# One unread projection matmul in each sub-slot of a masked cross attention's loop, and more buffers for its exponentials and query copies

### Which function is being tuned?

```python
def _L1_xattn_ref(query, key, value, mask, Wq, bq, Wk, bk, Wv, bv, Wo, bo):
    B, T, D, H = (2, 256, 128, 16)
    DK = D // H
    q = _split_heads(query @ Wq.T + bq)
    k = _split_heads(key @ Wk.T + bk)
    v = _split_heads(value @ Wv.T + bv)
    scores = jnp.einsum('bhtd,bhsd->bhts', q, k) * (1.0 / np.sqrt(DK))
    scores = jnp.where(mask[:, None, None, :], scores, -jnp.inf)
    attn = jax.nn.softmax(scores, axis=-1)
    out = jnp.einsum('bhts,bhsd->bhtd', attn, v)
    return out.transpose(0, 2, 1, 3).reshape(query.shape[0], -1, D) @ Wo.T + bo
...
x = _layernorm(x + _L1_xattn_ref(x, ctx_1024, ctx_1024, mask_BxS2_bk0, ...), axis=-1)
```

### What does the change do?

Each `q4_scores` from the eighth on is preceded by one matmul of a full 128 by 128 weight with 512 columns; it writes the PSUM banks that the scores then overwrite. The exponentials get 12 slots in place of 8, the query copies 4 in place of 2. All four query copies run before the first exponential, where the fourth ran after the fourth exponential, and three of the four `q_split` come later in VectorE's order.

```diff
--- before.py
+++ after.py
@@ -687,14 +687,15 @@
         early.close()
 
 
+        PS4 = 12
         Qrh = sb("q4_w_hi", [128, 4 * D], F32R, stack=late4)
         Qrl = sb("q4_w_lo", [128, 4 * D], F32R, stack=late4)
-        xq = sg[:]
-        rq = sb("q4_rounded", [128, 2, T], F32R, stack=late4)
+        xq = [sg[:, 0, :], sg[:, 1, :], h1[:, 0, :], h1[:, 1, :]]
+        rq = sb("q4_rounded", [128, 4, T], F32R, stack=late4)
         Yq = sb("q4_packed", [128, 4, T], F32R, stack=late4)
         Qx = sb("q4_packed_with_max", [128, 4, T], F32R, stack=late4)
         mxt = sb("max4", [128, 2, 2, 128], stack=late4)
-        P4 = sb("exp4", [128, 8, 2 * S], stack=late4)
+        P4 = sb("exp4", [128, PS4, 2 * S], stack=late4)
         OS = sb("attended4_T_raw", [128, T], stack=late4)
         rs4 = sb("sums4_inverse", [128, TT, 4], stack=late4)
         att4 = sb("attended4", [128, TT, D], stack=late4)
@@ -1344,6 +1345,9 @@
                 pe.wait_ge(s_qy, t + 1)
             if m >= 2:
                 pe.wait_ge(s_xm, m - 1)
+            if m >= 7:
+                for a in range(1):
+                    pe.matmul(psum[:, 2 * (m % 2) + a, :], Qrh[:, 0:D], xh[:], start=True, stop=True)
             q = slice(b * S + i * 128, b * S + i * 128 + 128)
             for a in range(2):
                 r = slice((2 * pair + a) * HROWS, (2 * pair + a) * HROWS + HROWS)
@@ -1390,7 +1394,7 @@
                     pe.wait_ge(s_xc, t)
             for j in range(4):
                 ins = pe.matmul(psum[j * HROWS:j * HROWS + VW, 6, b * S:b * S + S], Vx[:, 4 * b + 2 * pair + a, 4 * t + j, :],
-                                P4[:, (4 * g + j) % 8, a * S:a * S + S], start=g % 4 == 0 and a == 0,
+                                P4[:, (4 * g + j) % PS4, a * S:a * S + S], start=g % 4 == 0 and a == 0,
                                 stop=g % 4 == 3 and a == 1, skip_group_check=True)
             if a == 1:
                 ins.then_inc(s_xp, 1)
@@ -1453,25 +1457,21 @@
 
             def q_copy(t):
                 act.wait_ge(s_qp, t + 1)
-                if t >= 2:
-                    act.wait_ge(s_qy, t - 1)
                 b = at["qb"][:, t:t + 1]
-                act.activation(xq[:, t % 2, :], psum[:, QBANK[t], :], ACT.Identity, bias=b)
-                act.activation(rq[:, t % 2, :], psum[:, QBANK[t], :], ACT.Identity, bias=b).then_inc(s_qe, 1)
+                act.activation(xq[t], psum[:, QBANK[t], :], ACT.Identity, bias=b)
+                act.activation(rq[:, t, :], psum[:, QBANK[t], :], ACT.Identity, bias=b).then_inc(s_qe, 1)
 
             def o_copy(t):
                 act.wait_ge(s_xp, 4 * t + 4)
                 act.activation(OS[:], psum[:, 6, :], ACT.Copy).then_inc(s_xc, 1)
 
-            for t in range(3):
+            for t in range(4):
                 q_copy(t)
             for n in range(8 * STEPS):
                 act.wait_ge(s_ST, n + 1)
-                if n >= 8:
-                    act.wait_ge(s_xp, n // 4 - 1)
-                act.activation(P4[:, n % 8, :], psum[:, 4 + n % 2, :], ACT.Exp, scale=SCALE4).then_inc(s_xe, 1)
-                if n == 3:
-                    q_copy(3)
+                if n >= PS4:
+                    act.wait_ge(s_xp, (n - PS4) // 4 + 1)
+                act.activation(P4[:, n % PS4, :], psum[:, 4 + n % 2, :], ACT.Exp, scale=SCALE4).then_inc(s_xe, 1)
                 if n % 16 == 3 and n > 16:
                     o_copy(n // 16 - 1)
             o_copy(3)
@@ -1485,8 +1485,8 @@
             def q_split(t):
 
                 dve.wait_ge(s_qe, t + 1)
-                dve.scalar_tensor_tensor(Yq[:, t, :], rq[:, t % 2, :].bitcast(F32), at["sel"][:, SEL_LO_Q:SEL_LO_Q + 1],
-                                         xq[:, t % 2, :], ALU.mult, ALU.add).then_inc(s_qy, 1)
+                dve.scalar_tensor_tensor(Yq[:, t, :], rq[:, t, :].bitcast(F32), at["sel"][:, SEL_LO_Q:SEL_LO_Q + 1],
+                                         xq[t], ALU.mult, ALU.add).then_inc(s_qy, 1)
 
             def maxima(m):
 
@@ -1517,13 +1517,14 @@
             q_split(0)
             for m in range(4):
                 maxima(m)
-            q_split(1)
             put_max(0)
             maxima(4)
-            q_split(2)
+            q_split(1)
             for m in range(5, 4 * STEPS):
                 maxima(m)
-                if m == 5:
+                if m == 11:
+                    q_split(2)
+                if m == 19:
                     q_split(3)
                 if m % 4 == 0:
                     put_max(m // 4 - 1)
```

### What did one profiled run look like?

How to read it: one execution, slowest core, us unless ns; L and a number is a source line. 1 busy time by engine, 2 the same in 40 slices (tenths; PEclk the granted TensorE clock), 3 DMA queues, 4 the chain that set the end, 5 groups by cost and what they waited for, 6 DMA issues and landing times.

```text
span 453.6 us, 6235 instructions
## 1 busy us (share of the span) xinstructions
PE 387.7 (85%) x2116; PEld 287.6 (63%) x2116; DVE 239.4 (53%) x459; ACT 210.4 (46%) x449; POOL 99.5 (22%) x115
## 2 busy tenths in 40 slices
PE   5898786999999867799999769588989886899993
PEld 4457463768888545689998655333334333698993
DVE  2759359798888736466664434844544301501114
ACT  2167335677777435266664303433333342444430
POOL 2050074494444121111130010000000000433320
PEclk9899959799999959699999967755555558699998
DMA  8500030133433001000000002000000000013200
GB/s 238 199 1 1 0 77 18 46 93 116 116 116 127 2 0 35 0 19 20 17 17 1 0 0 94 0 0 1 1 1 0 1 0 1 23 48 93 86 30 23
DMA packets 10083, 18.87 MB, mean 42 GB/s; under 512 B 1096, under 2 KB 3024, under 8 KB 9936
## 3 DMA queue, kind: packets, MB, share of 16 engines
q1 hardware_dynamic: 10064, 18.61, 13.5%
HBM read 18.35 MB, written 0.26 MB: 41 GB/s over the span
## 4 chain that ended last, share of the span: by engine, by line
PE 68%; DVE 11%; ACT 8%; issue 7%; DMA 3%; POOL 1%; SPq 1%; POOLq 0%; DVEq 0%; ACTq 0%
PE psum L232 8%; PE psum L233 8%; PE psum L234 8%; PE psum L1392 7%; PE psum L1376 6%; PE psum L1623 4%; PE psum L1350 3%; PE psum L1120 2%; DMA pk_cross<-pack_cross 2%; ACT silu_gate L1199 2%; ACT exp L1472 2%; PE psum L1137 1%; PE psum L924 1%; PE psum L209 1%; ACT probs_early L1202 1%
## 5 line engine op out<-in xcount | busy, mean ns | idle before, releaser
L1472 ACT ACTIVATE exp<-psum 128x512 f32<-128x512 f32 x64 | 34.8, 596 | 52.0 <-PE psum L1392 35.6
L204 POOL TENSOR_TENSOR rstd<-vare,minus_half 128x4 f32<-128x4 f32 x6 | 6.1, 1016 | 211.0 <-DVE vare L194 198.6
L1498 DVE TENSOR_REDUCE max<-psum 128x2 f32<-128x1024 f32 x32 | 39.0, 1223 | 20.8 <-PE psum L1350 20.6
L785 POOL TENSOR_TENSOR pair_lo<-pair_raw,pair_hi 128x384 fp32r<-128x384 f32 x33 | 35.5, 1077 | 39.6 <-ACT pair_hi L817 39.4
L1376 PEld LDWEIGHTS psum<-q_packed_with_max,k_packed 32*128 32x128 f32 x128 | 22.0, 296 | 34.1 <-ACT exp L1472 27.3
L232 PE MATMUL psum<-xh,pair_hi 128*128 128x512 f32 x98 | 41.8, 427 | 0.0
L1376 PE MATMUL psum<-q_packed_with_max,k_packed 32*128 32x256 f32 x128 | 31.5, 481 | 10.8 <-ACT exp L1472 10.1
L233 PE MATMUL psum<-xh,pair_lo 128*128 128x512 f32 x98 | 40.5, 414 | 0.0
L234 PE MATMUL psum<-xl,pair_hi 128*128 128x512 f32 x98 | 40.1, 409 | 0.0
L1392 PE MATMUL psum<-exp,v_packed 128*9 128x256 f32 x256 | 32.3, 607 | 0.0
L1676 DVE SCALAR_TENSOR_TENSOR experts_summed<-psum,comb,experts_summed 128x128 f32<-128x128 f32 x32 | 9.0, 344 | 41.9 <-PE psum L1623 41.9
(11 more groups left out here) (299 smaller groups left out, 857.5 us busy)
## 6 DMA issues: line engine op xcount, KB each, us to landing
pair_raw<-pairs_w SPq DMA_DIRECT2D x33, 256.0 KB, 2.6
expert_up_raw<-up_w SPq DMA_DIRECT2D x8, 258.0 KB, 2.7
expert_down_raw<-down_w SPq DMA_DIRECT2D x8, 256.0 KB, 2.6
head_w_raw<-heads_w SPq DMA_DIRECT2D x8, 192.0 KB, 2.4
pk_cross<-pack_cross SPq DMA_DIRECT2D x1, 1026.5 KB, 9.1
pk_masked<-pack_masked SPq DMA_DIRECT2D x1, 646.5 KB, 10.3
pk_heads<-pack_heads SPq DMA_DIRECT2D x1, 577.0 KB, 9.6
pk_front<-pack_front SPq DMA_DIRECT2D x1, 448.0 KB, 3.4
```

The lines of the kernel that those rows point to most:

```text
L785: pool.tensor_tensor(wlo[:, slot, :], raw[:, slot, 0:384], whi[:, slot, 0:384].bitcast(F32), ALU.subtract).then_inc(s_wlo, 1)
L1472: act.activation(P4[:, n % 8, :], psum[:, 4 + n % 2, :], ACT.Exp, scale=SCALE4).then_inc(s_xe, 1)
L1498: dve.tensor_reduce(rows[:, 2 * pair:2 * pair + 2, ROW_MAX], psum[:, 2 * (m % 2):2 * (m % 2) + 2, :], AX, ALU.max).then_inc(s_xm, 1)
```

### What were the times without the change?

| what | value |
| --- | --- |
| median of 3 runs | 454.6 us |
| profiled execution, its own time | 455.56 us |
| span in its trace | 453.6 us |
| mean granted TensorE clock | 0.83 |
| PE busy, of the span | 387.7 us, 85% |
| DVE (VectorE) busy | 239.4 us, 53% |
| ACT (ScalarE) busy | 210.4 us, 46% |
| PE in the chain that ended last | 68% |

### What happened to the run time?

Run time went up by 1.9%.

The median rose from 453.25 to 461.98 us (4 runs each): ratio 1.0187, 95% interval 1.0127 to 1.0247. The change made the kernel slower, by 1.3% at the least.

The account below looks back on a forecast made before the run. PE was taken to bound the fifth attention's loop, paced by its clock and waits for exponentials. At the upper clock the loop saves 27 us, the stall 2.5: about 425, given as 427 us for clock falls, range 414 to 453.

Parts of the forecast that it names:

- that the unread matmuls keep the clock at 1.0 for most of the loop: Fifth attention's loop: full matmuls in 25 sub-slots held likelier than not to keep the clock at 1.0; 427 us.
- PE's wait of 2.51 us for VectorE: Before the loop, PE stood while the fourth query was copied and split; removing this stall was to save 2.5 us.
- The price of one unread matmul: In the loop at clock 0.50: an estimated 0.43 us each, 11 us for 25, giving about 453 us.
- What the slots and the order give: Fifth attention's loop: waits for exponentials (10.1 us) and the stall behind VectorE removed, 12.6 us in all.
- The upper clock's sum: Loop sub-slot at upper clock: 0.65, 0.25, 0.32 and 0.52 us, 1.74 in all; loop about 61 us with transposes.
- The slower side: Clock stays low and PE waits elsewhere for what slots freed: plus 11 less 2.5, 463 us; slower by over 1%, 0.10.

### Why was the prediction wrong?

**The main cause.** The kernel became slower (453.25 to 461.98 us) because the unread matmul in the loop costs 25.5 us while TensorE's clock stays at 0.50: without that matmul, and with all else of the change, the kernel took 436.46 us. The other parts, 12 slots, 4 query copies and the new order, are a gain of 15.8 us (452.3 to 436.46) that the matmul more than eats. In the traces' fifth stage alone the cost is 22.6 us and the gain 14.2.

**The step that failed: that the unread matmuls keep the clock at 1.0 for most of the loop.** The prediction gave 427 us on it. They hardly met the upper clock: it fell at about 285.2 us, when the first of them had only just begun (284.91), after a stretch since 281.4 in which PE made narrow scores between waits of 0.67, 0.53 and 0.70 us. At 0.50 they did not bring it back, though PE was busy 10.00 us of 10. The prediction had the sign of this in its own rows, that before the change the clock fell in the gap between the full matmuls and the loop, and drew from it only that full matmuls are wanted in the loop. The change left that gap open. It took out PE's wait of 2.51 us for VectorE in it, but that wait began at 289.63 us, after the clock had fallen at about 289.2.

When three unread matmuls each were put before four scores by query at the entry, the clock stayed at 1.00 until PE stood 1.20 us behind ScalarE's first copy of the attended sums (450.21 us). With that copy moved two exponentials later as well, it stayed there through the loop: 421.31 us with the unread matmul in each sub-slot, and 409.46 and 418.82 us in two runs with none past the entry. So the clock in the loop hung on the entry and on that stop, and unread matmuls past the entry were not needed for it.

**The price of one unread matmul was mis-sized.** For a clock at 0.50 the prediction took 0.43 us each, 11 us in all, and came to 453. Measured are 0.90 us each by the stage and 1.02 by the medians; a steady sub-slot grew from 2.13 to 3.14 us. The 0.43 is what a full matmul costs behind another full one: a second one in each sub-slot added 0.42 us. One alone among matmuls of 32 rows costs more. About 0.42 us of its 1.01 are the columns, as a matmul of the same columns in one band of 32 rows showed (2.55 us a sub-slot, 447.33 us). The other 0.59 go with the full height among those bands: its weight load (0.29 us) no longer runs beside the scores ahead of it, nor the next scores' load (0.28 us) beside it.

**What the slots and the order give came out near, not term by term**: 12.6 us forecast (10.1 of waits for exponentials, 2.5 of the wait for VectorE), 14.2 measured in the stage and 15.8 in all. PE's wait for exponentials fell only by 6.5 us, from 10.1 to 3.6, with and without the unread matmuls; the 3.6 are three stops behind ScalarE's copies, which the 12 slots left. The rest of the gain is not assigned to a term here.

**The upper clock's sum came out, with errors that cancel**: 1.74 us a sub-slot and 61 us for the loop were forecast, 1.84 and 59.9 us measured with the entry kept full and the copy made later. In that sub-slot the scores by key took 0.43 us (0.65 forecast, from a row that begins at 288.98 and so lies across the fall of the clock), the unread matmul 0.43 (0.32, a third of a run of three), the scores by query 0.43 (0.25) and the attend matmuls 0.55 (0.52).

**The slower side** was given at 463 us, 1 us from the result, but for another reason: of the gain only 2.5 us were to be left, the freed wait turning up elsewhere, at a price of 11 us. Gain and price were each some 12 to 14 us larger, and cancelled: that the figure came so near is luck.

### What carries over to other kernels?

Before adding work to hold a clock, find in the windows where the clock falls and what the engine did just ahead; mend that entry or that stop first, and then ask whether the added work is still needed. Price a matmul that is put between others by the distance between its neighbours' starts with and without it, among the very neighbours it will have, and at the clock that would be there if the plan fails: here one that uses all row bands, alone between matmuls of one band, also took the cover from weight loads, 0.59 of its 1.01 us. And when a change has a gain and a cost, time its parts apart: here a diff that made the kernel 8.73 us slower held a gain of 15.8 us.

### What did the runs show of the hardware that was not expected?

Nearly the same loop ran at either level of the clock. With 12 slots, no unread matmul in the loop and the clock lost at its entry, it stayed at 0.50, with steady sub-slots of 2.13 us (436.46 us in all). With full matmuls kept up over the entry and the copy later, but none past the entry, it stayed at 1.00, with sub-slots of 1.22 and 1.67 us in turn and PE busy 4.84 to 5.00 us of 5 from 290 to 330 us (409.46 us). A PE that is busy all of the time does not by that get its clock back: after the change it was busy 10.00 us of 10 from 290 to 310 us at 0.50. And one wait of 1.20 us, set by where ScalarE makes a copy, stood ahead of the fall in two kernels, with one and with two unread matmuls in a sub-slot; with the copy later the wait was gone and the clock stayed.

A full-height matmul of 512 columns has no one price at 0.50: 0.42 us behind another full-height one, 1.01 us alone between matmuls of 32 rows.
